# Differences, reciprocals, products and residual addition once for the four tiles of a batch

## What was changed

`residual`, `attention` and the addition to xr work on all four tiles at once instead of two and two. On VectorE the calls for the first half, which stood at the start of the next slot, go; those for the second half, behind `route(m4, 12)` and `positions(m4)`, now do all four tiles. GpSimd's first addition between its second and third group of scatters goes, and the one at the end of its slot does all. `stats2` keeps two halves, but both now stand at the place of the second. The order of the other calls stays. `scaled_sums` of a batch's first tile waits in addition until the product of the batch before has been taken.

```diff
--- before.py
+++ after.py
@@ -152,7 +152,7 @@
 SHARED = 16
 SCALES = 17
 PIECES = 4
-LN_STEPS, S_STEPS, MX_STEPS, ARG_STEPS, X_STEPS, ATT_STEPS, ROUTE_STEPS, PLACE_STEPS = 8, 5, 2, 6, 2, 4, 13, 9
+LN_STEPS, S_STEPS, MX_STEPS, ARG_STEPS, X_STEPS, ATT_STEPS, ROUTE_STEPS, PLACE_STEPS = 8, 5, 2, 6, 2, 2, 13, 9
 
 
 def build(nc, x, adj, W, a, Wg, bg, W1, b1, W2, b2, const, out):
@@ -476,10 +476,10 @@
                                    rowt[:, Q.q, :, 0:D // 2].bitcast(FP16), ALU.subtract) \
                     .then_inc(S["lo_ready"], 1)
 
-            def add(R, half):
-                hold(pool, S["att_steps"], R.n * ATT_STEPS + 2 * half + 2, S["pool_turns"])
-                xh = xr[:, bass.ds(R.n * NT + 2 * half, 2), :]
-                pool.tensor_tensor(xh, xh, att[:, 2 * half:2 * half + 2, :], ALU.add).then_inc(S["x1_ready"], 1)
+            def add(R):
+                hold(pool, S["att_steps"], R.n * ATT_STEPS + ATT_STEPS, S["pool_turns"])
+                xh = xr[:, R.n * NT:(R.n + 1) * NT, :]
+                pool.tensor_tensor(xh, xh, att[:, :, :], ALU.add).then_inc(S["x1_ready"], 1)
 
             def body(at):
                 p0, m1, m2, m3, m4 = at(0), at(-1), at(-2), at(-3), at(-4)
@@ -495,13 +495,11 @@
                     rstd2(m2)
                 if m4:
                     scatter(m4, 1)
-                if m1 and not tail(m1):
-                    add(m1, 0)
                 if m4:
                     scatter(m4, 2)
                     scatter(m4, 3)
                 if m1 and not tail(m1):
-                    add(m1, 1)
+                    add(m1)
 
             hold(pool, S["ld_const"], 16, S["pool_turns"])
 
@@ -829,33 +827,31 @@
                 dve.wait_ge(S["o_ready"], R.n * NT + nt + 1)
                 if nt == 0:
                     dve.wait_ge(S["exp_ready"], R.n + 1)
+                    ge(dve, S["att_steps"], R.n * ATT_STEPS)
                 f = Ex[:, R.p, 2:4, nt, :].rearrange("p q h -> p h q").unsqueeze(3).to_broadcast([P, H, 2, HD + 1])
                 dve.tensor_tensor(T[:, nt], Ob[nt % 2][:, 0:H * VW].rearrange("p (h q v) -> p h q v", q=2, v=HD + 1),
                                   f, ALU.mult).then_inc(S["t_steps"], 1)
 
-            def residual(R, half):
-
-                ts = slice(2 * half, 2 * half + 2)
-                dve.wait_ge(S["t_steps"], R.n * NT + 2 * half + 2)
-                dve.tensor_tensor(T[:, ts, :, 0, :], T[:, ts, :, 0, :], T[:, ts, :, 1, :], ALU.subtract) \
+            def residual(R):
+
+                dve.wait_ge(S["t_steps"], R.n * NT + NT)
+                dve.tensor_tensor(T[:, :, :, 0, :], T[:, :, :, 0, :], T[:, :, :, 1, :], ALU.subtract) \
                    .then_inc(S["sum_ready"], 1)
 
-            def attention(R, half):
+            def attention(R):
 
                 c = Chain(dve, S["att_steps"], ATT_STEPS, R.n)
-                c.k = 2 * half
-                ts = slice(2 * half, 2 * half + 2)
-                dve.wait_ge(S["sum_ready"], R.n * 2 + half + 1)
-                ge(dve, S["x1_ready"], R.n * 2 + half - 1)
-                c.did(dve.reciprocal(rec[:, ts, :], T[:, ts, :, 0, HD]))
+                dve.wait_ge(S["sum_ready"], R.n + 1)
+                ge(dve, S["x1_ready"], R.n)
+                c.did(dve.reciprocal(rec[:, :, :], T[:, :, :, 0, HD]))
                 c.wait()
                 c.did(dve.tensor_tensor(
-                    att[:, ts, :].rearrange("p t (h d) -> p t h d", d=HD), T[:, ts, :, 0, 0:HD],
-                    rec[:, ts, :].unsqueeze(3).to_broadcast([P, 2, H, HD]), ALU.mult))
+                    att[:, :, :].rearrange("p t (h d) -> p t h d", d=HD), T[:, :, :, 0, 0:HD],
+                    rec[:, :, :].unsqueeze(3).to_broadcast([P, NT, H, HD]), ALU.mult))
                 if tail(R):
                     c.wait()
-                    xh = xr[:, R.n * NT + 2 * half:R.n * NT + 2 * half + 2, :]
-                    dve.tensor_tensor(xh, xh, att[:, ts, :], ALU.add).then_inc(S["x1_ready"], 1)
+                    xh = xr[:, R.n * NT:(R.n + 1) * NT, :]
+                    dve.tensor_tensor(xh, xh, att[:, :, :], ALU.add).then_inc(S["x1_ready"], 1)
 
             def low_rows(Q):
 
@@ -867,7 +863,7 @@
 
                 c = Chain(dve, S["ln2"], LN_STEPS, R.n)
                 c.k = 4 * half
-                hold(dve, S["x1_ready"], R.n * 2 + half + 1, S["dve_turns"])
+                hold(dve, S["x1_ready"], R.n + 1, S["dve_turns"])
                 if half == 0:
                     hold(dve, S["nb2_ready"], R.n, S["dve_turns"])
                 stats(c, xr[:, bass.ds(R.n * NT, NT), :], bs2, mv2, [2 * half, 2 * half + 1])
@@ -1107,14 +1103,10 @@
                     dve.wait_ge(S["small_ready"], 32)
                 if at.s == 3:
                     scales()
-                if m2:
-                    residual(m2, 0)
                 if m4:
                     route(m4, 8)
                 if m3:
                     shift2(m3)
-                if m2:
-                    attention(m2, 0)
                 if m4:
                     route(m4, 9)
                 if at.s == -1:
@@ -1146,13 +1138,13 @@
                 if m4:
                     route(m4, 12)
                 if m2:
-                    residual(m2, 1)
+                    residual(m2)
                 if p0:
                     arguments(p0)
                 if m4:
                     positions(m4)
                 if m2:
-                    attention(m2, 1)
+                    attention(m2)
                 if m4:
                     chosen(m4)
                 if p0:
@@ -1165,8 +1157,6 @@
                     scaled_sums(m1, 0)
                 if at.s is not None and 0 <= at.s and at.s + 3 < len(GROUPS):
                     group_stats(at.s + 3)
-                if m2:
-                    stats2(m2, 0)
                 if m3:
                     route(m3, 0)
                 if m3:
@@ -1182,6 +1172,7 @@
                     if tail(m3):
                         low_rows(m3)
                 if m2:
+                    stats2(m2, 0)
                     stats2(m2, 1)
                 if m3:
                     route(m3, 4)
@@ -1241,10 +1232,8 @@
                                              ALU.mult, ALU.add).then_inc(S["y_ready"], 1)
 
             b13, b14, b15 = Batch(NB - 3), Batch(NB - 2), Batch(NB - 1)
-            residual(b15, 0)
             route(b13, 8)
             shift2(b14)
-            attention(b15, 0)
             route(b13, 9)
             difference(b13)
             route(b13, 10)
@@ -1252,9 +1241,9 @@
             route(b13, 11)
             scaled_sums(b15, 3)
             route(b13, 12)
-            residual(b15, 1)
+            residual(b15)
             positions(b13)
-            attention(b15, 1)
+            attention(b15)
             chosen(b13)
             places(b13)
             stats2(b15, 0)
```

## The computation

```python
def gnn(x, adj, W, a):                      # H = 4 heads, HD = 32
    h = (x @ W).reshape(Bq, Nq, H, HD).transpose(0, 2, 1, 3)
    s1 = jnp.einsum('bhnd,hd->bhn', h, a[:, :HD])
    s2 = jnp.einsum('bhmd,hd->bhm', h, a[:, HD:])
    e = leaky_relu(s1[:, :, :, None] + s2[:, :, None, :], 0.2)
    e = jnp.where(adj[:, None, :, :] == 0, -jnp.inf, e)
    out = jnp.einsum('bhnm,bhmd->bhnd', softmax(e), h)
    return out.transpose(0, 2, 1, 3).reshape(Bq, Nq, H * HD)

def ffn(x, Wg, bg, W1, b1, W2, b2):         # E = 8, K = 2
    topk_scores, topk_idx = top_k(einsum('bsd,ed->bse', x, Wg) + bg, K)
    combine = sum over k of softmax(topk_scores)[k] * one_hot(topk_idx[k])
    for e in range(E):
        y = relu(x @ W1[e].T + b1[e]) @ W2[e].T + b2[e]
        out = out + combine[..., e:e + 1] * y
    return out

x = x + gnn(layernorm(x), adj, W, a)
x = x + ffn(layernorm(x), Wg, bg, W1, b1, W2, b2)
```

## The kernel as it stood

| | |
|---|---|
| median of 3 runs | 633.05 us (630.92 to 635.54) |
| profiled execution, own time | 634.19 us |
| its span | 632.3 us |
| VectorE busy | 527.3 us (83%) |
| TensorE matmuls busy | 480.3 us (76%) |
| ScalarE busy | 448.0 us (71%) |
| GpSimd busy | 431.3 us (68%) |
| granted TensorE clock, mean | 0.926 |
| GpSimd additions to xr (L482) | 22.2 us in 28, from 54.3 to 310.4 us |

### Its profile

The page is one execution under the profiler, slowest core; times in us unless marked ns, Lnnn a source line. Parts: engine busy times, 40 slices in busy tenths (PEclk is TensorE's granted clock), DMA queues, the critical chain, the costliest instruction groups (busy, mean ns, idle before and its releaser), DMA issues.

```text
span 632.3 us, 22386 instructions
## 1 busy us (share of the span) xinstructions
PE 480.3 (76%) x7450; PEld 438.6 (69%) x7509; DVE 527.3 (83%) x1577; ACT 448.0 (71%) x908; POOL 431.3 (68%) x384
## 2 busy tenths in 40 slices
PE   0787888766797877988785775889999999999000
PEld 0576877766697877978784665778888888888000
DVE  4789898989999999999998796668887788877197
ACT  1584888877887888888823855578888888886164
POOL 2242347888888888888886687777777777777400
PEclk9997899889988999999986899899999999999655
DMA  9921222022222322321112235233333323321399
GB/s 320 399 92 62 69 69 77 28 93 94 56 71 98 103 98 95 98 94 36 33 40 69 65 100 140 81 82 91 87 92 92 89 80 88 87 80 51 109 368 321
DMA packets 60781, 67.93 MB, mean 107 GB/s; under 512 B 7266, under 2 KB 46317, under 8 KB 60416
## 3 DMA queue, kind: packets, MB, share of 16 engines
q1 hardware_dynamic: 41936, 44.31, 22.8%
q0 software_dynamic: 8816, 17.46, 8.3%
q10 hardware_dynamic: 9920, 4.73, 2.6%
HBM read 44.16 MB, written 23.22 MB: 107 GB/s over the span
## 4 chain that ended last, share of the span: by engine, by line
issue 33%; DVE 29%; POOL 16%; DMA 8%; PE 7%; ACT 5%; POOLq 1%; SPq 1%; DVEq 0%; ACTq 0%
POOL expert_out L519 11%; DVE edge L816 3%; DVE G L824 3%; DVE bs L719 3%; PE bank L1369 2%; POOL expert_rows L469 2%; DMA G<-in_L_ffn_W 2%; ACT xn L575 2%; DVE T L833 2%; DMA adji<-expert_out 2%; DVE mv L722 1%; PE bank L1360 1%; DVE sc L759 1%; DVE s L895 1%; DMA G<-expert_out 1%
## 5 line engine op out<-in xcount | busy, mean ns | idle before, releaser
L519 POOL DMA_INDIRECT expert_out<-late,bidx x142 | 165.5, 1165 | 47.9 <-issue 45.3
L469 POOL DMA_INDIRECT expert_rows<-rowt,idx x128 | 150.2, 1174 | 40.1 <-issue 33.1
L570 ACT ACTIVATE G<-bank,s2c 128x512 uint8<-128x512 f32 x256 | 153.7, 703 | 0.0
L673 ACT ACTIVATE late<-bank,b1s,sc 128x256 f32<-128x256 f32 x284 | 137.3, 563 | 13.7 <-PE bank L1543 12.9
L1369 PE MATMUL bank<-V,G 128*128 128x66 bf16 x3072 | 133.0, 199 | 4.6 <-issue 1.6
L1369 PEld LDWEIGHTS bank<-V,G 128*128 128x128 fp8e4 x3072 | 122.9, 101 | 9.4 <-issue 2.5
L1560 PE MATMUL bank<-W2h,G 128*128 x1704 | 107.6, 220 | 18.1 <-DVE late L1239 16.7
L1560 PEld LDWEIGHTS bank<-W2h,G 128*128 128x128 f16 x1704 | 97.5, 98 | 34.1 <-issue 34.1
L1543 PE MATMUL bank<-late,W1h 128*128 128x256 f16 x852 | 107.2, 277 | 0.0
L1224 DVE TENSOR_TENSOR G<-late,G 128x1024 f16<-128x1024 f32 x71 | 87.0, 1226 | 2.4
L1543 PEld LDWEIGHTS bank<-late,W1h 128*128 x852 | 81.9, 100 | 9.1
(11 more groups left out here) (168 smaller groups left out, 747.6 us busy)
## 6 DMA issues: line engine op xcount, KB each, us to landing
adji<-in_adj SPq DMA_DIRECT2D x16, 1024.0 KB
V<-expert_rows SPq DMA_DIRECT2D x71, 130.0 KB
adji<-expert_out SPq DMA_DIRECT2D x8, 512.0 KB, 5.5
G<-expert_out SPq DMA_DIRECT2D x8, 512.0 KB, 7.7
expert_out<-late,bidx POOLq DMA_INDIRECT x142
G<-in_L_ffn_W SPq DMA_DIRECT2D x1, 2048.0 KB, 13.3
late<-in_L_ffn_W SPq DMA_DIRECT2D x1, 2048.0 KB, 9.8
expert_rows<-rowt,idx POOLq DMA_INDIRECT x128
```

What stands on the lines that cost most here:

```text
L469: pool.indirect_dma_start(xs, bass.IndirectOffsetOnAxis(ap=idx[:, Z.q, k, j:j + 1], axis=0), rowt[:, Z.q, j, :], None).then_inc(scattered[ ...
L519: pool.indirect_dma_start(ybuf, bass.IndirectOffsetOnAxis(ap=bidx[:, B.o, t:t + 1], axis=0), ysb[:, B.q, t, :], None, bounds_check=2 * TOK ...
L570: act.activation(Gs[:, M.p, h // 2, mt, :, h % 2], zb[h][:, :], ACT.Sign, bias=s2c[:, M.p, mt, h:h + 1]).then_inc(S["z_used"], 1)
L673: act.activation(h32[:, U.p, c, :], Up[U.p][c // 2][:, (c % 2) * BLK:(c % 2 + 1) * BLK], ACT.Relu, bias=b1s[:, bass.ds(ex * NC + c, 1)], s ...
```

## Expected

The prediction took VectorE's queue to bound each of sixteen attention slots, GpSimd close behind. 5.5 plus 2 minus 1, about 6.5 us off 633.05 us, gave 626.5 us, range 619 to 636.

## On the chip

New time over old: 0.9902, so faster.

The changed kernel takes 628.63 us (626.63 to 629.56, seven runs), the kernel before 635.03 us (630.92 to 636.23, seven runs): ratio 0.9902, 95% interval 0.9879 to 0.9926. By these medians 6.4 us went (4.7 to 7.7 us by the interval), where 6.5 us had been forecast. The profiled execution of the changed kernel took 627.77 us, with a span of 625.7 us against 632.3 us.

A forecast was written before the change was run, and what follows sets the result against it.

The forecast's parts named there:

- A slot lasts as long as VectorE's queue, with GpSimd close behind.: Attention stage's sixteen batch slots: VectorE, busy 17.5 of 18 us, sets the slot; GpSimd has only short issue gaps.
- 0.35 us a slot from merged VectorE instructions, 5.5 us over sixteen.: VectorE, each slot: merged difference and product save 0.05 us each, one reciprocal with its wait 0.23 us; 5.5 us in all.
- The surplus of the scatter behind the early addition, 1.89 against 0.96 us, goes with that addition, 0.8 us in each of ten slots.: GpSimd, ten scattering slots: the first row scatter after the early addition loses its surplus, 0.8 us a slot.
- the upper figure of 12 us: Whole kernel: up to 12 us off 633.05 us if GpSimd sets the slot.
- The later, longer addition can stretch others; count half of the relief.: Slots: diag and one-hot stretched beside the early addition get relief; half counted, 0.1 to 0.2 us a slot.
- The last batches cost about 1 us of latency.: Last two batches: the undivided chain adds about 1 us of latency, subtracted from the gain.
- The rival, GpSimd idling for the later product and then delaying the low part: Slots: late product, then 1.4 us addition holds VectorE, 0.5 us a slot more than saved; 641 us; over 1% slower: 0.14.
- 5.5 and 2 us: Slots: the two gains in the forecast sum, 5.5 us from VectorE over sixteen slots and 2 us more, before 1 us latency.

## Afterwards

### Why the time was forecast rightly and the account of it was not

The slots are counted from one copy `V<-Ex` on VectorE to the next, from 0 on; scatters begin in slot 4. The edge conversion is `edge<-adji`, the mask `G<-G,edge`, both on VectorE; the low part is GpSimd's `V<-V`.

The main cause of the measured 6.4 us (635.03 to 628.63 us, ratio 0.9902): the change shortens both VectorE's and GpSimd's queue, and both are without slack in the slots, where an instruction of one engine makes one of the other stand still. In slots 4 to 7, where 6.9 us went, the time for which VectorE's instructions were held (what they took beyond the shortest of their own form) fell from 13.2 to 6.1 us. Neither the moved addition nor two half additions at the new place bring the whole of it. With GpSimd's early addition moved behind its scatters, and the first half of the late statistics beside the second, the ratio to the kernel before was 1.0013 (0.9989 to 1.0036), no gain. With VectorE's halves merged on top of that it was 0.9955 (0.9938 to 0.9972). With one addition in place of two it is the whole change, 0.9902 (0.9883 in a second measurement). The place of the statistics counts as well: the changed kernel with their first half back at its old place had 0.9945 (0.9922 to 0.9969). The reverse test: half an addition of 0.74 us added on GpSimd in each of 14 slots cost 10.8 us, as much as its whole length, and a half difference of 0.34 us added on VectorE for each of 15 batches cost 2.5 us of 5.1, which is not clear of noise. VectorE's merging with GpSimd's order left as it was has not been run.

Point by point:

- "A slot lasts as long as VectorE's queue, with GpSimd close behind." Half right. GpSimd isn't behind: in slots 8 to 11 an addition of 0.74 us more on it lengthened each slot by 0.8 us, and 0.34 us more on VectorE by 0.5 us. VectorE's queue looked full because time in which it is held counts as busy. In the changed kernel an edge conversion takes 2.42 us in slots 6 to 12 and 1.2 us in slots 0 to 3, and in slots 8 to 12 a copy of 32 elements 1.57 to 1.68 us instead of 0.19.
- "0.35 us a slot from merged VectorE instructions, 5.5 us over sixteen." The price was put a little too high: by medians from start to start the whole difference took 0.63 us where 0.61 had been worked out, but two halves had taken 0.70; the merged reciprocal takes 0.26 us where two took 0.44, and the product 0.64 us where two took 0.68. That saves 0.29 us a slot, 4.6 us over sixteen. The step that failed is the multiplication by sixteen. In the first four slots the gain was 2.6 us, more than 1.2; in slots 8 to 11 the slot got 0.3 us longer.
- "The surplus of the scatter behind the early addition, 1.89 against 0.96 us, goes with that addition, 0.8 us in each of ten slots." Wrong, though it didn't enter the 6.5 us but only the upper figure of 12 us. In the kernel before, of the eleven scatters that stand behind an early addition seven take 0.99 us and only four 1.88 or 1.89, so it isn't the addition. It is VectorE's second mask: a scatter of 1.97 us is still there in the changed kernel and ends 0.84 us after the mask, and in the trace before those four ended 0.87 us after it. All scatters together rose from 150.2 to 154.7 us.
- "The later, longer addition can stretch others; count half of the relief." The relief was there: the stretched small operations at the early addition are gone, and one addition takes 1.28 us in the mean (1.4 had been estimated) where two took 1.59. What came in exchange was missed in size. The edge conversions alone went from 26.2 to 37.3 us in sum, because GpSimd's queue now puts addition and low part beside the copy and the edge conversion of VectorE (in slots 13 to 15 the conversion takes 4.79, 3.67 and 4.69 us, 2.92 or 2.93 before).
- Not seen at all: slots 6 and 7. There GpSimd lagged 2 us behind, after slots 4 and 5, in which it has a further group of reciprocal deviations to compute besides its scatters; that the lag comes from them is likely but not shown. The two engines then held each other at the worst places (a comparison of 32 elements for 2.61 us, a power of 2.07 us that takes 1.04 us clean, and in slot 7 a product of 4 elements for 2.62 us, for whose successors GpSimd then waited 1.20 us), and the slots took 21.64 and 20.17 us. With the shorter queues they take 18.49 and 17.02 us. These 6.3 us are nearly the whole net gain in this pair of executions. Moving the early addition and the statistics alone brought 4.7 of them (19.94 and 17.17 us), and lost them in later stretches.
- "The last batches cost about 1 us of latency." The stretch after the last slot grew by 0.9 us (323.0 to 324.0 us), but the other runs show it anywhere from 321.7 to 325.9 us, so this is no confirmation.
- The rival, GpSimd idling for the later product and then delaying the low part, is not in the trace: from slot 4 on (the addition that begins at 116.57 us) GpSimd goes from its last scatter straight into the addition, but for 0.20 us in one slot.

So the forecast of 6.5 us was met by luck, with a sum whose terms were not those of the chip: 5.5 and 2 us were put in evenly and came in fact as 9.5 us in eight slots, less about 3 us given back afterwards. That VectorE's time counts, and that its saving is a few us, was right.

What stays open: how much of a saving is left at the end depends on which instructions of the two queues happen to meet. Putting 0.78 us of statistics back ahead of the edge conversion took 0.8 us off the one hold and added 0.8 us to another, left slots 8 to 11 at 18.4 us and made the kernel about 3 us slower (ratio 0.9945 against 0.9902 and 0.9883). A rule that would forecast slots 12 to 14 (53.2 to 59.5 us over the profiled executions, one of each kernel and two of the changed one) wasn't found.

### What to carry to other kernels

When VectorE and GpSimd both seem full, compare the same small instruction in different slots: where a 32-element operation takes 0.19 us in one and 1.7 us in another, its busy time is waiting for the other engine, and the sum of the queue is not the time of the slot. Read for each long row whether it ends together with a row of the other engine, and test with an added instruction on each engine which queue's time comes out in full, by stretches and not only in the total. A saving per slot is only to be multiplied by the number of slots if slots of every kind (filling up, with extra work, steady) were looked at.

### What the runs showed of the hardware

In the eight traces here, VectorE's copies, conversions and element-wise instructions with all operands in SBUF and GpSimd's additions, low part and low rows exclude each other for their whole length, down to instructions of a few elements: a product of 128x4 stood for 2.62 us, a copy of 128x32 for 1.67 us. All 45 copies `V<-Ex` and all 40 edge conversions that began inside such an instruction of GpSimd, and would have ended in it at their usual length, were stretched. I had expected a slower run of both, not a stop. It isn't so beside every GpSimd instruction: all 37 small subtractions (`s<-s`, 128x32) that began inside GpSimd's power (`rs<-rs,cst`) took their usual 0.19 us.

The issue of an indirect DMA by GpSimd is held by VectorE's mask (two uint16 operands in SBUF) and edge conversion too. Behind a mask or an edge conversion that had begun before it, it took 1.97 and 1.79 us instead of 0.96 and ended 0.84 to 0.87 us after VectorE's instruction; one that had begun 0.03 us before an edge conversion took 1.38 us and ended 0.12 us after it (204.45 to 205.83 against 204.48 to 205.71 us, kernel before). The Trainium skill, SBUF — State Buffer, "SBUF: two separate sides", describes descriptors that GpSimd can't write while VectorE runs an instruction in a two-port mode, which fits the rows beside the edge conversion. For `tensor_tensor` the same page of the Trainium skill reports under "Who interferes with whom" a measurement in which it did not stall a DMA; the mask is a `tensor_tensor`, and here it did, so the measurement decides.
